# The state space's skip term, moved from VectorE to GpSimd and TensorE

## The chip, the cores and the metric

The kernel runs on one core of one Trainium2 chip. The metric is the device time of one execution in microseconds. The time before is the median of three runs: 669.13 us (666.74 to 673.25).

## The reference

The input x has 16 images of 64 channels and 32x32 points. Four blocks follow one another, each `x = x + block(groupnorm(x))`: a selective state space (Mamba) layer over the 1024 points of an image, a 3x3 convolution with a pointwise one, an attention over the points, and a shifted bilinear sampling with a pointwise convolution. The change lies in the first block:

```python
xz = x @ W_in.T                      # xs, z = the two halves of xz
xs = silu(causal_conv4(xs) + conv_b)
dt = softplus(...); deltaA = exp(dt * A); deltaBx = dt * B * xs
h[t] = deltaA[t] * h[t-1] + deltaBx[t]      # state of 2 for each channel
ys[t] = sum_n h[t, n] * C[t, n]
y = ys + xs * D_param                # the skip term
y = y * silu(z)                      # the gate
out = y @ W_out.T                    # then a layer norm over the 64 channels
```

So the projected output is `W_out (ys * silu(z)) + W_out (D * xs * silu(z))`.

## The kernel before

Two images share the 128 partitions (64 channels each), so the work is eight pairs of [128, 1024], and in the state space each pair is two halves of 512 points. A half has the number n = 2p + h. There is no scheduler: each engine has its own program written out by hand, and semaphores tie them together. Every engine takes its instructions strictly in the order written.

**Input stage (to about 56 us).** VectorE takes the statistics of each pair (L501) and adds the convolution's taps (`taps`, L522, three instructions a pair). GpSimd normalises a pair into G (`normal`, L1336), adds the layer norm's bias to X (`add_bias`, L1341) and makes the inverse deviations of four batches of statistics (`power`; the last batch is IN_D, for pairs 6 and 7). TensorE projects G to xs and z (L1544, L1551). ScalarE applies silu: z to ZS (`siluz_done`), xs after the taps to XS, which is the tile RA (`silux_done`).

**State space.** TensorE, VectorE, ScalarE and GpSimd each run one `turn` a half. In the turn of half n:

- TensorE: `dt` of half n+2 (L1594), `project_out` of half n-1 (L1612: W_out times tY), `variance` of half n-1 (L1618, the mean of the squares that ScalarE makes of L1612's result), `states` of half n+1 (L1601, four matmuls: two for B, two for C). All are f32 matmuls of 128x512.
- VectorE: `inputs` (L590), `scan` (L598, twice), `outputs` (L605, the product with C), `skip` (L610), `soft` of half n+2 (L582), then `norm` (L616) and `residual0` (L621) of half n-1.
- ScalarE: `square` of half n-1 (L1052), the four steps of the softplus of half n+2 (L1004 to L1016), `inverse_sd` of half n-1 (L1058, L1059), `grow` of half n+1 (L1045 twice), the logarithm for half n+2 (L1038), and sums of an earlier half (L1076).
- GpSimd: `soft` of a half (L1379, L1380, L1382) and `output` of a half (L1388 adds the two states' parts, L1389 multiplies by the gate into tY, `y_done`), in turn. `output` waits for `hc_done`, which `skip` sets.

The result of `project_out` stands in bank 5 of PSUM, and is squared, normalised and read by the residual there; so the next `project_out` waits for `blk0_done` of the half before, which L621 sets. The last output (half 15) is VectorE's own (`output_last`, L628, L629) and goes to bank 7.

The tile EX holds [128, 2048]: its first half is tR (the inverse deviation), its second is tY. The tile R (12 x 1024 columns) serves the attention's operands later; in the first block most of it is free. In the attention, two rows of each operand stack hold -1: VectorE sets those of the first stack at its start (L516), GpSimd those of the others (`minus`, L1478).

SP's queue issues the loads, then zeroes parts of eight DRAM planes, then waits for the second block's data moves (`moves`, L422).

Of the kernel before, what the change touches and what calls it, by code (L numbers as in the profile page):

```python
# [23 lines left out]
F32 = mybir.dt.float32  # L24
# [87 lines left out]
def build(nc, x, pack, out):  # L112
    with ExitStack() as ctx:
# [104 lines left out]
        TMP = RB[:, PAIRS * L:2 * PAIRS * L]  # L218
        G = [TMP[:, b * L:(b + 1) * L] for b in range(2)]
        AC = [TMP[:, (2 + b) * L:(3 + b) * L] for b in range(2)]  # L220

# [105 lines left out]
        def picture(p):  # L327
# [5 lines left out]
            dt_mm b_mm c_mm o_mm v_mm e_done dta_read u_done dt_read nd_done ln_done dt_done dtx_done  # L333
            b_read da_done scan_done c_read hc_done y_done y_last sq_done r_done normed0 blk0_done sums_done
            g1_ready ua_done ub_first ub_done shifted_even shifted_odd moved_even moved_odd conv_mm y1_done w1_mm x1_done
# [14 lines left out]
        def _(sp):  # L350
# [31 lines left out]
            for t in SCRATCH:  # L382
                body = t[HEAD:HEAD + P * PLANE, :].rearrange("(p m) o -> p (m o)", p=P)
                sp.dma_start(body[:, GAP:PLANE], ZERO[:, 0:GAP]).then_inc(s["gaps_zero"], 16)
                sp.dma_start(t[0:HEAD, :].rearrange("m o -> o m"), ZERO[0:1, 0:HEAD]).then_inc(s["gaps_zero"], 16)
                sp.dma_start(t[HEAD + P * PLANE:NPLANE, :].rearrange("m o -> o m"), ZERO[0:1, 0:64])\
                    .then_inc(s["gaps_zero"], 16)

            def plane(p):
# [60 lines left out]
        def _(v):  # L450
# [63 lines left out]
            link(v.memset(ONE, 1.0))  # L514
            for par in range(2):
                i = v.memset(stack(0, par, 1)[96:98, :].bitcast(F32), -1.0)  # L516
            i.then_inc(s["minus_done"], 1)
            def taps(p, b):
# [87 lines left out]

            def skip(p, h):
                n = 2 * p + h
                v.wait_ge(s["c_read"], n + 1)
                v.scalar_tensor_tensor(tA[h][0], half(XS, p, h), col("dpar"), tA[h][0], ALU.mult, ALU.add)\  # L610
                    .then_inc(s["hc_done"], 1)

            def norm(p, h):
# [10 lines left out]
            def output_last():  # L624

                v.wait_ge(s["hc_done"], 2 * PAIRS)
                v.wait_ge(s["o_mm"], 2 * PAIRS - 2)
# [3 lines left out]
            def turn(p, h, lead=True, lag=True, tail=False):  # L631
# [3 lines left out]
                outputs(p, h)  # L635
                skip(p, h)
                if tail:
# [340 lines left out]
        def _(a):  # L978
# [53 lines left out]
            a.wait_ge(s["setup_done"], 1)  # L1032

            def soft_log(p, h):
                n = 2 * p + h
# [62 lines left out]
            soft_log(0, 1)  # L1098
            grow(0, 0)
            turn(0, 0, lag=False)  # L1100
            turn(0, 1)
# [222 lines left out]
        def _(g):  # L1324
# [14 lines left out]
            def add_bias(p):  # L1339
                g.wait_ge(s["g_ready"], p + 1)  # L1340
                g.tensor_scalar(X[:, p, :], X[:, p, :], 1.0, col("lnb"), ALU.mult, ALU.add).then_inc(s["xb_done"], 1)  # L1341

            g.memset(ZERO, 0.0).then_inc(s["zero_set"], 1)
            power(IN_A, 0, 1)
# [11 lines left out]
            add_bias(2)  # L1356
            normal(4)
            power(IN_D, 6, PAIRS)
            add_bias(3)
            normal(5)  # L1360
            add_bias(4)
            g.wait_ge(s["coef_ready"], IN_D + 1)
            normal(6)
# [20 lines left out]
            def output(p, h):  # L1384
                n = 2 * p + h
                g.wait_ge(s["hc_done"], n + 1)
                need(g, s["o_mm"], n - 1)
                link(g.tensor_tensor(tY[h], tA[h][0], tA[h][1], ALU.add))  # L1388
                g.tensor_tensor(tY[h], tY[h], half(ZS, p, h), ALU.mult).then_inc(s["y_done"], 1)  # L1389

            g.wait_ge(s["silux_done"], PAIRS)
            g.wait_ge(s["siluz_done"], PAIRS)
            soft(0, 0)
            soft(0, 1)
            output(0, 0)
            soft(1, 0)
# [22 lines left out]
            for p in range(5):  # L1419
                g1(p)  # L1420


# [41 lines left out]
            def gather(p):  # L1464
# [10 lines left out]
            def minus(b):  # L1475

                for par in range(2):
                    g.memset(stack(b, par, 1)[96:98, :].bitcast(F32), -1.0).then_inc(s["minus_done"], 1)  # L1478
                    need(g, s["minus_done"], 2 * b + par)

# [47 lines left out]
        def _(t):  # L1528
# [75 lines left out]
            def project_out(p, h):  # L1604
                n = 2 * p + h
                if isinstance(p, int) and (p, h) == (PAIRS - 1, 1):
                    t.wait_ge(s["y_last"], 1)
# [294 lines left out]
            for p in range(1, PAIRS):  # L1902
                turn1(p, extras.get(p, {}))
            t.wait_ge(s["minus_done"], 1)
            t.wait_ge(s["x1_done"], 2 * PAIRS - 2)
            attend(0, 0, lag=False, first=True)
            t.wait_ge(s["minus_done"], 5)
            for p in range(1, PAIRS - 1):
# [119 lines left out]
```

## Time and profile before

| what | value |
|---|---|
| median of 3 runs | 669.13 us (666.74 to 673.25) |
| profiled execution, its own time | 670.69 us |
| its span in the profile | 668.7 us, 8799 instructions |
| mean granted TensorE clock | 0.99 |
| busy: TensorE | 610.2 us (91%) |
| busy: VectorE | 520.9 us (78%) |
| busy: GpSimd | 396.4 us (59%) |
| busy: ScalarE | 387.1 us (58%) |

The span is the time between the first and the last instruction of the profiled execution; the execution's own time lies around it and is 2.0 us longer. Busy shares are over the whole span, which has four blocks with different limits, so a stage has to be read by itself. In the timelines a row has the start and the duration in us, the engine, the line, the operation, what it writes and reads with shapes, the number of instructions, and in brackets how long the engine stood idle before it and what ended that. Instructions are pipelined: the next may start before the duration of the last is over. PE is TensorE, DVE VectorE, ACT ScalarE, POOL GpSimd. A TensorE row "x2" is one f32 matmul, which runs as two records.

### The profile page before, as it was taken

The page shows a single profiled execution, that of the slowest core. Times are in us where ns is not written, and L with a number is a line of the kernel's source. Part 1 is how long each engine was busy: PE and PEld are TensorE (multiplying, and loading weights), DVE is VectorE, ACT ScalarE, POOL GpSimd, SP SyncE. Part 2 cuts the span into 40 slices and gives each one's busy share as a digit, 9 for nine tenths or more (in the row PEclk, how much of TensorE's full clock was granted, in tenths as well). Part 3 has the DMA queues.
Part 4 walks back from the last instruction along what each step waited for, and adds up shares of the span by engine and source line. Part 5 has one row for each costly group of instructions (what it writes and reads, how often), then busy time and mean ns, then how long its engine had stood idle before and what let it go on. Part 6 is the DMA issues. An engine that isn't in the chain of part 4 may idle for free.

```text
span 668.7 us, 8799 instructions
## 1 busy us (share of the span) xinstructions
PE 610.2 (91%) x2926; PEld 257.9 (39%) x2926; DVE 520.9 (78%) x840; ACT 387.1 (58%) x696; POOL 396.4 (59%) x251
## 2 busy tenths in 40 slices
PE   7888588888878999999999999999999999999987
PEld 6436233332245233223444434334444344433324
DVE  6996889999983448878868878698887988866662
ACT  2478289999854533306468485574755846557400
POOL 2563477888831213011995959759488395898710
PEclk9999799999999999999999999989999999999989
DMA  9700000000003548340403003040040310003663
GB/s 333 278 1 1 0 0 0 0 0 0 0 2 75 138 108 196 73 96 0 95 1 86 9 5 90 0 96 0 34 95 0 99 30 34 0 35 109 204 224 126
DMA packets 19798, 44.74 MB, mean 67 GB/s; under 512 B 5160, under 2 KB 5288, under 8 KB 19632
## 3 DMA queue, kind: packets, MB, share of 16 engines
q1 hardware_dynamic: 17040, 35.11, 18.1%
q10 hardware_dynamic: 1440, 4.55, 2.8%
q0 software_dynamic: 1280, 4.60, 2.4%
q8 instruction: 22, 0.36, 0.2%
q14 instruction: 16, 0.13, 0.1%
HBM read 10.42 MB, written 13.02 MB: 35 GB/s over the span
## 4 chain that ended last, share of the span: by engine, by line
PE 56%; DVE 26%; issue 8%; ACT 5%; POOL 3%; DMA 0%; DVEq 0%; POOLq 0%; ACTq 0%
PE PS L1805 14%; PE PS L1792 10%; PE PS L1770 7%; PE PS L1678 6%; DVE SM L765 5%; DVE RB L522 4%; PE PS L1937 3%; PE PS L1759 3%; PE PS L1687 2%; DVE RB L598 2%; DVE PS L590 2%; DVE RB L605 1%; DVE SM L501 1%; PE PS L1557 1%; DVE RB L794 1%
## 5 line engine op out<-in xcount | busy, mean ns | idle before, releaser
L765 DVE TENSOR_REDUCE SM<-PS 128x1 f32<-128x512 f32 x256 | 164.4, 683 | 50.2 <-PE PS L1770 50.0
L1202 ACT ACTIVATE RB<-PS 128x512 f32<-128x512 f32 x256 | 138.9, 595 | 89.6 <-PE PS L1792 87.4
L1451 POOL TENSOR_TENSOR RB<-RB 128x1024 f32<-128x1024 f32 x60 | 141.4, 2376 | 15.6 <-DVE RB L908 10.0
L1792 PE MATMUL PS<-R 98*128 98x512 f32 x256 | 96.3, 453 | 5.7 <-ACT RB L1202 5.6
L1770 PE MATMUL PS<-R 96*128 96x512 f32 x256 | 87.5, 412 | 5.1 <-DVE SM L765 4.5
L1805 PE MATMUL PS<-RB 128*64 128x512 f32 x320 | 85.6, 616 | 0.3 <-ACT RA L1218 0.2
L1792 PEld LDWEIGHTS PS<-R 98*128 98x128 f32 x256 | 39.6, 189 | 87.4 <-ACT RB L1202 52.3
L1601 PE MATMUL PS<-RA,W 128*128 (+1 forms) x128 | 61.2, 620 | 8.3 <-DVE RB L598 8.1
L1770 PEld LDWEIGHTS PS<-R 96*128 96x128 f32 x256 | 48.0, 190 | 36.7 <-DVE SM L765 22.6
L1451 POOL TENSOR_TENSOR EX<-EX,RB 128x1024 f32<-128x1024 f32 x24 | 56.4, 2371 | 2.1 <-issue 1.2
L1805 PE MATMUL PS<-RB,RA 128*64 128x512 f32 x192 | 52.6, 627 | 0.2 <-ACT RA L1218 0.2
L1439 POOL TENSOR_TENSOR WS<-RA,WS 128x512 fp32r<-128x512 f32 x12 | 19.5, 1631 | 50.3 <-ACT WS L1176 40.2
L1678 PE MATMUL PS<-RB,WC 128*64 128x512 f32 x168 | 41.1, 606 | 0.9 <-DVE RB L713 0.9
L1601 PEld LDWEIGHTS PS<-RA,W 128*128 128x128 f32 x128 | 23.9, 196 | 42.9 <-issue 26.3
L598 DVE TENSOR_TENSOR_SCAN RB<-RB,PS 128x512 f32<-128x512 f32 x32 | 38.3, 1238 | 0.6
L1140 ACT ACTIVATE RB<-X,SM 64x1024 f32<-64x1024 f32 x15 | 18.5, 1243 | 26.9 <-PE PS L1678 15.5
L1388 POOL TENSOR_TENSOR EX<-RB 128x512 f32<-128x512 f32 x15 | 19.2, 1277 | 23.8 <-DVE RB L610 23.8
L501 DVE BATCH_NORM_STATS2 SM<-X 128x6 f32<-128x512 f32 x48 | 31.6, 683 | 1.3 <-DMA X<-x 1.0
L1208 ACT ACTIVATE R<-PS 2x512 fp32r<-2x512 f32 x32 | 17.2, 582 | 24.5 <-PE PS L1782 24.4
L522 DVE SCALAR_TENSOR_TENSOR RB<-PS,W,RB 128x1023 f32<-128x1023 f32 (+2 forms) x24 | 30.6, 1279 | 0.7
L1379 POOL TENSOR_TENSOR RB<-RB 128x512 f32<-128x512 f32 x16 | 20.4, 1273 | 15.7 <-ACT RB L1038 15.7
L1416 POOL TENSOR_SCALAR RB<-X,SM 128x1024 f32<-128x1024 f32 x8 | 10.1, 1270 | 30.7 <-DVE SM L705 17.7
(212 smaller groups left out, 1039.0 us busy)
## 6 DMA issues: line engine op xcount, KB each, us to landing
R<-WS SPq DMA_DIRECT2D x72, 128.0 KB, 2.4
planes<-R SPq DMA_DIRECT2D x8, 528.0 KB
X<-x SPq DMA_DIRECT2D x8, 512.0 KB, 8.0
RB<-RB SPq DMA_DIRECT2D x32, 128.0 KB, 4.1
RB<-RB ACTq DMA_DIRECT2D x14, 280.5 KB, 3.7
out<-X SPq DMA_DIRECT2D x7, 512.0 KB
planes<-RA SPq DMA_DIRECT2D x6, 544.5 KB, 3.3
R<-R SPq DMA_DIRECT2D x20, 128.0 KB, 2.5
```

Source lines behind the costliest of these rows:

```text
L501: return v.bn_stats(BST[:, p, h, :], half(X, p, h))
L522: i = v.scalar_tensor_tensor(AC[b][:, j:L], xp[:, 0:L - j], col("cw%d" % (3 - j)), AC[b][:, j:L], ALU.mult, ALU.add)
L598: i = v.tensor_tensor_scan(tB[h][j], tA[h][j], bank(1 + j), first, ALU.mult, ALU.add)
L765: v.tensor_reduce(MX[:, par, tile, h:h + 1], bank(2 + h), AX.X, ALU.max)\
L1202: act(slot[:, h * HALF:(h + 1) * HALF], bank(4 + h), ACT.Exp).then_inc(s["p_ready"], 1)
L1379: link(g.tensor_tensor(tM[h], tM[h], tU[h], ALU.add))
L1451: i = g.tensor_tensor(out, out, PT[j % SLOTS][par], ALU.add)
L1601: i = mm(bank(1 + 2 * o + j), mat("bc%d" % (2 * o + j)), half(XS, p, h))
L1678: i = mm(conv_out(k, h), WC[:, 3 * k + dx, :], u[:, y, dx:dx + WW], start=(k == 0 and dx == 0), stop=(k == 1 and dx == 2))
L1770: mm(bank(2 + h), stack(b, par, 0)[0:96, tile * P:(tile + 1) * P], stack(b, par, 1)[0:96, h * HALF:(h + 1) * HALF]).then_inc(s["s_mm"], 1)
L1792: mm(bank(4 + h), stack(b, par, 1)[0:98, j * P:(j + 1) * P], stack(b, par, 0)[0:98, h * HALF:(h + 1) * HALF]).then_inc(s["t_mm"], 1)
L1805: i = mm(PS[par * C:(par + 1) * C, h, :], V[b][:, j, par * C:(par + 1) * C], PT[j % SLOTS][par][:, h * HALF:(h + 1) * HALF], start=(j == 0 ...
```

## The change

In the order of the diff below: SP, VectorE, ScalarE, GpSimd, TensorE. The skip term leaves VectorE. GpSimd multiplies XS and ZS of each pair in the input stage (`skipped`, eight times [128, 1024], into the two halves of EX in turn); SP moves each product from EX to XZ (behind the zeroing of the planes), which lies in columns 4L to 12L of R. ScalarE scales W_out's rows by D once (`skip_weights`, behind the first `grow`), into the place of the weights "winx", which are no longer needed. `project_out` becomes two matmuls into one accumulation: the scaled weights with XZ, then W_out with tY. `output` on GpSimd waits for `c_read` (L605) in place of `hc_done`. The rows of -1 of the first stack, which overlap XZ, are set by GpSimd after the fifth normalisation of the second block.

```diff
+        XZ = R[:, 4 * L:12 * L].bitcast(F32).rearrange("p (a n) -> p a n", a=PAIRS)
+        WOD = mat("winx")
...
+            for p in range(PAIRS):
+                sp.wait_ge(s["xzp_done"], p + 1)
+                sp.dma_start(XZ[:, p, :], EX[:, p % 2 * L:(p % 2 + 1) * L]).then_inc(s["xz_odd" if p % 2 else "xz_even"], 16)
...
-            for par in range(2):
-                i = v.memset(stack(0, par, 1)[96:98, :].bitcast(F32), -1.0)
-            i.then_inc(s["minus_done"], 1)
...
-            def skip(p, h):
-                n = 2 * p + h
-                v.wait_ge(s["c_read"], n + 1)
-                v.scalar_tensor_tensor(tA[h][0], half(XS, p, h), col("dpar"), tA[h][0], ALU.mult, ALU.add)\
-                    .then_inc(s["hc_done"], 1)
...
                 outputs(p, h)
-                skip(p, h)
...
+            def skip_weights():
+                a.wait_ge(s["wout_done"], 1)
+                a.wait_ge(s["xz_mm"], 2 * PAIRS)
+                a.wait_ge(s["xz_even"], 64)
+                act(WOD, mat("wout"), ACT.Identity, scale=col("dpar")).then_inc(s["wod_done"], 1)
...
+            def skipped(p):
+                g.wait_ge(s["silux_done"], p + 1)
+                g.wait_ge(s["siluz_done"], p + 1)
+                need(g, s["xz_odd" if p % 2 else "xz_even"], 16 * (p // 2))
+                g.tensor_tensor(EX[:, p % 2 * L:(p % 2 + 1) * L], XS[:, p, :], ZS[:, p, :], ALU.mult).then_inc(s["xzp_done"], 1)
...
             normal(4)
+            skipped(0)
             power(IN_D, 6, PAIRS)
             add_bias(3)
             normal(5)
             add_bias(4)
+            skipped(1)
             g.wait_ge(s["coef_ready"], IN_D + 1)
             normal(6)
...
-                g.wait_ge(s["hc_done"], n + 1)
+                g.wait_ge(s["c_read"], n + 1)
...
+            for p in range(2, 7):
+                skipped(p)
             soft(0, 0)
             soft(0, 1)
+            skipped(7)
+            g.wait_ge(s["xz_odd"], 64)
             output(0, 0)
...
             for p in range(5):
                 g1(p)
+            g.wait_ge(s["g1_ready"], 5)
+            minus(0)
...
             def project_out(p, h):
                 n = 2 * p + h
+                last = isinstance(p, int) and (p, h) == (PAIRS - 1, 1)
+                if last:
                     t.wait_ge(s["dt_read"], 2 * PAIRS)
+                else:
+                    need(t, s["blk0_done"], n)
+                mm(product(p, h), WOD, half(XZ, p, h), start=True, stop=False)
+                if last:
+                    t.wait_ge(s["y_last"], 1)
                 else:
                     t.wait_ge(s["y_done"], n + 1)
-                    need(t, s["blk0_done"], n)
-                mm(product(p, h), mat("wout"), tY[h]).then_inc(s["o_mm"], 1)
+                mm(product(p, h), mat("wout"), tY[h], start=False, stop=True).then_inc(s["o_mm"], 1)
...
-            t.wait_ge(s["wout_done"], 1)
+            t.wait_ge(s["wod_done"], 1)
+            t.wait_ge(s["xz_even"], 64)
             turn(0, 1)
+            t.wait_ge(s["xz_odd"], 64)
             with t.Fori(1, PAIRS - 1) as p:
```

On TensorE, the first turn of the loop's body reads so before (the ISA and register rows are waits and addresses for the pair that the loop is at; L1594 is `dt`, L1612 `project_out`, L1618 `variance`, L1601 `states`):

```order
L1594 ISA
L1594 MATMUL PS<-RA,WDT 128x512
L1610 ISA
L100 REGISTER_ALU
L1612 MATMUL PS<-EX,W 128x512
L1618 MATMUL PS<-RB,W 128x512
L100 ISA
L1601 ISA
L1601 MATMUL PS<-RA,W 128x512 x4
```

and so now (L1614 is `dt`, L1631 the new matmul from R, L1636 the projection of tY, L1642 `variance`, L1621 `states`):

```order
L1614 ISA
L1614 MATMUL PS<-RA,WDT 128x512
L100 ISA
L1631 ISA
L1631 MATMUL PS<-R,W 128x512
L1635 REGISTER_ALU
L1636 MATMUL PS<-EX,W 128x512
L1642 MATMUL PS<-RB,W 128x512
L100 ISA
L1621 ISA
L1621 MATMUL PS<-RA,W 128x512 x4
```

The new matmul stands between `dt` and the projection of tY; the wait for the residual of the half before now stands ahead of the new matmul, the wait for y behind it.

On GpSimd, between the last biases of the input stage and the first output of the state space, before (L1371 makes start addresses, L1379 to L1382 are `soft`, L1388 and L1389 `output`):

```order
L1341 TENSOR_SCALAR X<-X,W 128x1024 x2
L1371 IOTA SM 128x1
L1371 IOTA SM 64x1 x2
L1379 TENSOR_TENSOR RB<-RB 128x512
L1380 TENSOR_TENSOR RB<-RB 128x512
L1382 TENSOR_TENSOR RB<-RB,RA 128x512
L1379 TENSOR_TENSOR RB<-RB 128x512
L1380 TENSOR_TENSOR RB<-RB 128x512
L1382 TENSOR_TENSOR RB<-RB,RA 128x512
L1388 TENSOR_TENSOR EX<-RB 128x512
L1389 TENSOR_TENSOR EX<-EX,RB 128x512
```

and now (L1352 is `skipped`):

```order
L1345 TENSOR_SCALAR X<-X,W 128x1024 x2
L1384 IOTA SM 128x1
L1384 IOTA SM 64x1 x2
L1352 TENSOR_TENSOR EX<-RA,RB 128x1024 x5
L1392 TENSOR_TENSOR RB<-RB 128x512
L1393 TENSOR_TENSOR RB<-RB 128x512
L1395 TENSOR_TENSOR RB<-RB,RA 128x512
L1392 TENSOR_TENSOR RB<-RB 128x512
L1393 TENSOR_TENSOR RB<-RB 128x512
L1395 TENSOR_TENSOR RB<-RB,RA 128x512
L1352 TENSOR_TENSOR EX<-RA,RB 128x1024
L1401 TENSOR_TENSOR EX<-RB 128x512
```

Five products stand ahead of the first softplus parts and one ahead of the first output; the other two lie further up among the normalisations.

## Rows read from the trace of the kernel before

**Rows 1.** One pair of the loop: stretch, length, busy us of each engine, granted clock, DMA.
```profile
102.99:118.80 15.81, 13.45 (x30) 4.82 (x28) 15.02 (x17) 14.19 (x30) 12.67 (x11) 1.00 0.00 0
```

**Rows 2.** Timeline of VectorE, one half of the loop from the readout on.
```profile
122.42 1.22 DVE L605 TENSOR_TENSOR RB<-PS,RB 128x1024 f32<-128x1024 f32 x1
123.79 0.75 DVE L610 SCALAR_TENSOR_TENSOR RB<-RA,W,RB 128x512 f32<-128x512 f32 x1
124.46 0.68 DVE L582 SCALAR_TENSOR_TENSOR RB<-PS,RB 128x512 f32<-128x512 f32 x1
...
126.08 0.75 DVE L621 SCALAR_TENSOR_TENSOR X<-PS,W,X 128x512 f32 x1 [0.16 <-DVE PS L616]
```

**Rows 3.** Timeline of TensorE, two halves of the loop.
```profile
118.24 1.02 PE L1594 MATMUL PS<-RA,WDT 128*128 x2
119.77 1.12 PE L1612 MATMUL PS<-EX,W 128*128 128x512 f32 x2 [0.51 <-POOL EX L1389]
121.58 1.13 PE L1618 MATMUL PS<-RB,W 128*128 128x512 f32 x2 [0.69 <-ACT RB L1052]
122.54 3.70 PE L1601 MATMUL PS<-RA,W 128*128 x8
126.08 1.02 PE L1594 MATMUL PS<-RA,WDT 128*128 x2
127.48 1.13 PE L1612 MATMUL PS<-EX,W 128*128 128x512 f32 x2 [0.38 <-POOL EX L1389]
129.37 1.12 PE L1618 MATMUL PS<-RB,W 128*128 128x512 f32 x2 [0.77 <-ACT RB L1052]
130.52 3.70 PE L1601 MATMUL PS<-RA,W 128*128 x8
```

**Rows 4.** Timeline of TensorE at the first projection of an output.
```profile
79.72 1.02 PE L1594 MATMUL PS<-RA,WDT 128*128 128x512 f32 x2
80.58 1.02 PE L1612 MATMUL PS<-EX,W 128*128 128x512 f32 x2
82.29 1.13 PE L1618 MATMUL PS<-RB,W 128*128 128x512 f32 x2 [0.69 <-ACT RB L1052]
```

**Rows 5.** Timeline of ScalarE in the half of rows 2.
```profile
120.93 0.60 ACT L1052 ACTIVATE RB<-PS 128x512 f32<-128x512 f32 x1 [0.82 <-PE PS L1612]
...
124.56 0.63 ACT L1059 ACTIVATE EX<-EX 128x512 f32<-128x512 f32 x1
```

**Rows 6.** The page's costliest groups: count, busy us, mean ns, idle before.
```profile
L1451 POOL TENSOR_TENSOR EX<-EX,RB 128x1024 f32<-128x1024 f32 x24 | 56.4, 2371 | 2.1 <-issue 1.2
```

**Rows 7.** Timelines of GpSimd and TensorE around the end of the input stage.
```profile
38.79 1.20 POOL L1336 TENSOR_SCALAR RB<-X,SM 128x1024 f32<-128x1024 f32 x1
...
60.73 1.26 POOL L1379 TENSOR_TENSOR RB<-RB 128x512 f32<-128x512 f32 x1 [14.60 <-ACT RB L1038]
...
76.32 1.26 POOL L1388 TENSOR_TENSOR EX<-RB 128x512 f32<-128x512 f32 x1 [7.68 <-DVE RB L610]
77.67 1.27 POOL L1389 TENSOR_TENSOR EX<-EX,RB 128x512 f32<-128x512 f32 x1
...
42.79 1.96 PE L1544 MATMUL PS<-RB,W 128*128 128x512 f32 x4 [0.24 <-DVE RB L522]
```

**Rows 8.** Transfers: landing times of L1127's moves (280.5 KB); the page's issues by size.
```profile
DMA to landing us min/median/max: 3.1/3.7/5.0
...
RB<-RB ACTq DMA_DIRECT2D x14, 280.5 KB, 3.7
...
X<-x SPq DMA_DIRECT2D x8, 512.0 KB, 8.0
```

**Rows 9.** Timeline of VectorE, the first instruction of its first turn.
```profile
70.61 1.22 DVE L590 TENSOR_TENSOR PS<-PS,RB 128x1024 f32<-128x1024 f32 x1
```

**Rows 10.** Timeline of GpSimd behind the fifth normalisation of the second block.
```profile
247.59 1.20 POOL L1426 TENSOR_SCALAR RB<-X,SM 128x1024 f32<-128x1024 f32 x1 [19.18 <-DVE SM L489]
```

**Rows 11.** Timelines of TensorE and VectorE at the end of the state space.
```profile
182.90 1.12 PE L1612 MATMUL PS<-EX,W 128*128 128x512 f32 x2 [1.28 <-POOL EX L1389]
...
194.76 0.69 DVE L628 TENSOR_TENSOR EX<-RB 128x512 f32<-128x512 f32 x1
```

More of the change, by code:

```diff
@@ L333, in build @@
             dt_mm b_mm c_mm o_mm v_mm e_done dta_read u_done dt_read nd_done ln_done dt_done dtx_done
-            b_read da_done scan_done c_read hc_done y_done y_last sq_done r_done normed0 blk0_done sums_done
+            b_read da_done scan_done c_read xzp_done xz_even xz_odd wod_done y_done y_last sq_done r_done normed0 blk0_done sums_done
             g1_ready ua_done ub_first ub_done shifted_even shifted_odd moved_even moved_odd conv_mm y1_done w1_mm x1_done
@@ L624, in output_last @@
             def output_last():
-                v.wait_ge(s["hc_done"], 2 * PAIRS)
+                v.wait_ge(s["c_read"], 2 * PAIRS)
                 v.wait_ge(s["o_mm"], 2 * PAIRS - 2)
@@ L1099, in _ @@
             grow(0, 0)
+            skip_weights()
             turn(0, 0, lag=False)
@@ L1341, in add_bias @@
                 g.tensor_scalar(X[:, p, :], X[:, p, :], 1.0, col("lnb"), ALU.mult, ALU.add).then_inc(s["xb_done"], 1)
+            def skipped(p):
+                g.wait_ge(s["silux_done"], p + 1)
+                g.wait_ge(s["siluz_done"], p + 1)
+                need(g, s["xz_odd" if p % 2 else "xz_even"], 16 * (p // 2))
+                g.tensor_tensor(EX[:, p % 2 * L:(p % 2 + 1) * L], XS[:, p, :], ZS[:, p, :], ALU.mult)                    .then_inc(s["xzp_done"], 1)
             g.memset(ZERO, 0.0).then_inc(s["zero_set"], 1)
@@ L1420, in _, with minus @@
                 g1(p)
+            def minus(b):
+                for par in range(2):
+                    g.memset(stack(b, par, 1)[96:98, :].bitcast(F32), -1.0).then_inc(s["minus_done"], 1)
+                    need(g, s["minus_done"], 2 * b + par + 1)
+            g.wait_ge(s["g1_ready"], 5)
+            minus(0)
             def normed(q):
@@ L1473, in gather @@
                         .then_inc(gathered[p], 16)
[L1475 to L1479, printed above, removed]
             g.wait_ge(s["coef_ready"], GN2A + 1)
@@ L1605, in project_out @@
                 n = 2 * p + h
-                if isinstance(p, int) and (p, h) == (PAIRS - 1, 1):
-                    t.wait_ge(s["y_last"], 1)
+                last = isinstance(p, int) and (p, h) == (PAIRS - 1, 1)
+                if last:
                     t.wait_ge(s["dt_read"], 2 * PAIRS)
                 else:
+                    need(t, s["blk0_done"], n)
[3 more added lines that the diff above has]
+                else:
                     t.wait_ge(s["y_done"], n + 1)
-                    need(t, s["blk0_done"], n)
-                mm(product(p, h), mat("wout"), tY[h]).then_inc(s["o_mm"], 1)
+                mm(product(p, h), mat("wout"), tY[h], start=False, stop=True).then_inc(s["o_mm"], 1)
             def variance(p, h):
@@ L1903, in _ @@
                 turn1(p, extras.get(p, {}))
-            t.wait_ge(s["minus_done"], 1)
+            t.wait_ge(s["minus_done"], 2)
             t.wait_ge(s["x1_done"], 2 * PAIRS - 2)
             attend(0, 0, lag=False, first=True)
-            t.wait_ge(s["minus_done"], 5)
+            t.wait_ge(s["minus_done"], 6)
             for p in range(1, PAIRS - 1):
```

## The prediction

> **What bounds the kernel now.** The table by stage first: the change lives in the first block, the selective state space, whose loop runs from 71 us [rows 9] to a few us past its last output at 195 [rows 11]; nothing behind it is touched but two small memsets. One pair of that loop [rows 1] takes 15.81 us, or 7.905 us a half. VectorE is busy 15.02 of it, ScalarE 14.19, TensorE 13.45, GpSimd 12.67, at a granted clock of 1.00. So VectorE is the bound and the other three are close behind; that closeness is the whole question. The chain of waits over the same stretch agrees: it runs mostly along VectorE's product, scan and readout, with GpSimd's output and one round over TensorE in between. Then the timelines, engine by engine. VectorE's rows [rows 2] show no gap over 0.16 us. TensorE [rows 3] has three waits a half: before L1612 for GpSimd's y (0.51, 0.38), before L1618 for ScalarE's square (0.69, 0.77), and in one half of the pair 0.19 us more between L1618 and the states (1.15 against 0.96), for VectorE's scan.
>
> **What leaves VectorE.** L610 goes. The next instruction, L582, starts 2.04 us after L605 starts [rows 2]; without the skip it could start about 1.26 after (L605's 1.22 and an issue gap). So 0.78 us of each half leaves VectorE, 12.5 us in sixteen halves. That would be the gain if VectorE stayed the bound: 7.905 - 0.78 = 7.12 a half.
>
> **What comes to TensorE.** Each half gets one more 128x512 f32 matmul (the D-scaled projection of the product), placed before the wait for y. Its price: L1594 and L1612 back to back start 0.86 us apart (79.72, 80.58 in [rows 4]). Now the turn of TensorE with this matmul in it, if it waits for nothing but its own round trip to ScalarE: L1594 0.86, new matmul 0.86, L1612 to L1618 1.71 [rows 4] (it is 1.81 in [rows 3], where L1612 starts from idle), L1618 to the states 0.96, the four state matmuls 3.54 (122.54 to 126.08). Sum 7.93 us. In the other half L1612 to L1618 takes 1.89 against 1.81, 0.08 more, so 8.01; mean 7.97. The wait for the square stays inside, since the new matmul stands ahead of L1612 and not between L1612 and L1618. So the matmul eats the wait for y and 0.4 us more, and TensorE takes over as the bound at 7.97 against 7.905. This is the main term.
>
> A second ring has the same length. From L1612's start (119.77) over the square (120.93), ScalarE's queue to the inverse deviation (124.56 plus 0.63), the norm and the residual L621 (ends 126.83) are 7.06 us [rows 2, 3, 5]; the new matmul needs that residual, about 0.1 us for the signal, then 0.86 to the next L1612, less 0.10 for the start from idle: 7.92. VectorE's freed time doesn't shorten it: L621 starts 0.89 us after the inverse deviation lands, with only the norm and its 0.16 us signal between.
>
> **The start of the loop.** The first L1612 is at 80.58 directly behind L1594 [rows 4]; with the new matmul between, 81.44, if y is there. GpSimd must first make the eight products, 2.37 us each by the nearest row, the 128x1024 additions into EX of the third block [rows 6]. Product 0 falls where GpSimd waits for the last statistics. Product 1 pushes pair 6's normalisation from 38.79 to 41.16, done 42.36; its projection starts at 42.79 and waits for VectorE's taps [rows 7], so 0.43 us of cover is left (bounds: nothing, or up to 2.37 if the cover were not there). Products 2 to 6 fall into GpSimd's 14.60 us wait before 60.73, that is from 46.13, at worst 2.37 later, 48.50. Each product leaves through one of two EX halves by a 512 KB transfer of duration d, so products 4 and 6 wait for transfers 2 and 4. Product 2 ends at 50.87, product 4 at 53.24 + d, product 6 at 55.61 + 2d, both first softplus parts 7.91 later (60.73 to 68.64, where the 7.68 us wait before 76.32 begins [rows 7]), product 7 2.37 later, its transfer d, and the first y 2.62 later (76.32 to 78.94): 68.51 + 3d. The nearest row for d is a 280.5 KB move between partitions, 3.1 to 5.0 us, median 3.7 [rows 8]. With 3.7, y is ready at 79.6, 1.8 us before it is wanted. The first VectorE product at 70.61 [rows 9] needs the first softplus at 55.61 + 7.4 + 3.96 = 67.0, so it is covered too. The limit is d = 4.31.
>
> The added waits stand in the same stretch. ScalarE waits for transfer 6, done at 55.61 + 3d = 66.7, before it scales the weights (128x128, some tenths); behind that on its queue stand the four softplus instructions of the third half, whose result VectorE wants only after three instructions that follow 70.61: covered. TensorE waits for the scaled weights and the even transfers before the turn that begins at 79.72, and for the odd ones (65.89 + 3d = 77.0) before the loop: covered as long as y is.
>
> The Trainium skill, "DMA: Bandwidth & Descriptors", section "Anatomy of one DMA — SWDGE (gpsimd) path", gives a fixed 2.0 us plus the bytes over 436 GB/s; an estimate from it for 512 KB is 3.2 us. By that y would be ready at 78.1 and the rival on the transfer below would fall away. The trace doesn't support so little: half the bytes took 3.7 [rows 8], where the rule makes 2.7, so I keep the row's value.
>
> **The rest.** The eight transfers stand on SP's queue after the zeroing and before the moves of the second block, which need the end of the first: nothing behind them waits. The two memsets of -1 leave VectorE's idle start (nothing gained) and go to GpSimd behind pair 4's normalisation, ahead of a wait of 19.18 us [rows 10]: nothing, some 2 us at most without that cover.
>
> **The end of the loop.** In the last two halves there is no softplus ahead, TensorE waits 1.28 us for y [rows 11], and VectorE's chain decides. There the removed skip does pay: 0.78 in the last half, and in the half before it something between nothing and 0.78, because the norm waits for ScalarE; I take half of it. Together 1.17.
>
> **The sum.** L1612 of the last loop half is 13 halves behind the first: now 182.90 [rows 11], then 81.44 + 13 x 7.97 = 185.05, so 2.15 later. Less 1.17: VectorE's last output L628 (194.76 now) comes 1.0 us later, and everything behind moves with it. The profiled execution took 670.69 us (span 668.7), so 671.7 by its own clock. Its time lies 1.56 above the median of the runs, 669.13; against that median I forecast 670.1. A measurement of this kernel can tell about 1%, 6.7 us, from no change.
>
> **Rivals.**
> (A, the forecast, 0.60) TensorE takes VectorE's place, 7.9 to 8.05 a half: 669 to 671.5.
> (B, 0.10, slower) The transfer takes longer than 4.31 us. The place is the first half: product 7 and its transfer stand ahead of the first output on GpSimd, three transfers in a row count. Price 3 x (d - 4.31): at the move's longest, 5.0, 2.1 us more, 672.2. The only row with 512 KB on that queue is the load from memory, 8.0 us to landing [rows 8]: 11.1 more, 681. It passes 1% from d = 6.2. For it: two EX halves serialise the products. Against it: the load's eight transfers queue behind one another, these don't, and the queue is empty by then.
> (C, 0.14, faster) The new matmul costs half because it partly overlaps its neighbours, 0.43: 7.54 a half and a first L1612 at 81.01. Then 81.01 + 13 x 7.54 = 179.0, less 1.17: 5.0 us gained, 664.1. For it: TensorE's records are busy only 13.45 of 15.81. Against it: L1594 and L1612 at 0.86 are already back to back. The far end is ScalarE's own 14.19 a pair, 7.10 a half: 81.44 + 13 x 7.10 less 1.17 is 10.3 earlier, 659.
> (D, 0.16, slower but small) The two rings, both near 7.95, add up: the new matmul waits for the residual, then loads its weights and starts from idle (0.10 to 0.2). At 8.2 a half: 81.44 + 106.6 = 188.0, 5.1 later, less 1.17: 4.0, so 673.1. For it: VectorE's freed time doesn't reach either ring.
>
> The range holds A and most of D, and C down to its price: 665.0 to 674.5 leaves out the far half of C and the costly end of B and D, under 2 in 10. A alone: 668 to 672.5. Faster by over 1% needs under 7.4 a half: 0.05. Slower by over 1% needs B beyond 6.2 us or D far beyond 8.2: 0.09. Within 1%: 0.86.
>
> **What would show it.** Right: VectorE shows gaps of about 0.8 us a half in the loop, most of them waiting for ScalarE's u or the inverse deviation; TensorE has no wait for GpSimd's y left, only that for the square; the L1612 of successive halves stand 7.9 to 8.05 apart. C is right if they stand near 7.5. B is right if the first output on GpSimd starts after 78.8 behind a transfer. D is right if the new matmul is preceded by a wait for the residual. The forecast is wrong if the loop's half falls below 7.7 or rises above 8.15, or if the input stage ends later than 70.6 on VectorE.

## The result, and the profile after

The changed kernel took 679.19 us (median of 4 executions, 674.76 to 681.50) beside 667.93 for the kernel before, a ratio of 1.0113 (95% interval 1.0062 to 1.0163). A later comparison gave 677.24 (10 executions, 674.31 to 680.99) beside 670.92, 1.0074 (1.0028 to 1.0120). So it is slower by about 1%; the forecast was 670.1, and its range ended at 674.5. The two differences, 11.3 and 6.3 us, are themselves 5 us apart; the traces account for about 6.

The profiled execution, the fastest of its four, took 674.76 us with a span of 673.0, 4.3 more than the span of 668.7 before. To see where, follow five marks through the timelines, in us from the span's start: VectorE's first product of its first turn (L590 before, L593 after), the first output projection on TensorE (L1612, L1636), the one 12 halves later, VectorE's last output (L628, L625), and the first 64x1024 instruction behind the state space (L833, L829).

| | first turn | first projection | 12 halves later | last output | next block |
|---|---|---|---|---|---|
| before | 70.61 | 80.58 | 174.90 | 194.76 | 208.79 |
| after | 73.34 | 85.05 | 182.18 | 200.90 | 215.04 |
| later by | 2.73 | 4.47 | 7.28 | 6.14 | 6.25 |

Two losses, then, one ahead of the loop and one in it, and a small gain at its end; together they make the next block 6.25 us late, so these losses lie in the stage that the change touches. Behind it this execution was 1.95 us quicker than that of before, which is no more than two executions of the changed kernel differ there (below). First the loop, by the window of one pair (columns as in [rows 1], which it answers):

```profile
99.11:115.27 16.16, 14.79 (x33) 5.61 (x32) 13.80 (x14) 14.27 (x29) 12.54 (x11) 1.00 0.00 0
```

VectorE fell from 15.02 to 13.80 and TensorE rose from 13.45 to 14.79, as an exchange of work should show; yet the pair takes 16.16 instead of 15.81, and now no engine is busy in more than 92% of it. Then not an engine sets the pace but a ring of waits. Here it is, once round: TensorE's timeline (answers [rows 3]; L1631 is the added matmul, L1636 the projection of y), then VectorE's (answers [rows 2]) and ScalarE's (answers [rows 5]).

```profile
99.11 1.02 PE L1614 MATMUL PS<-RA,WDT 128*128 x2
100.13 1.12 PE L1631 MATMUL PS<-R,W 128*128 x2
101.09 1.02 PE L1636 MATMUL PS<-EX,W 128*128 128x512 f32 x2
102.80 1.12 PE L1642 MATMUL PS<-RB,W 128*128 128x512 f32 x2 [0.69 <-ACT RB L1055]
103.76 3.61 PE L1621 MATMUL PS<-RA,W 128*128 x8
107.21 1.02 PE L1614 MATMUL PS<-RA,WDT 128*128 x2
108.21 1.12 PE L1631 MATMUL PS<-R,W 128*128 x2
109.17 1.02 PE L1636 MATMUL PS<-EX,W 128*128 128x512 f32 x2
```

```profile
105.18 0.69 DVE L585 SCALAR_TENSOR_TENSOR RB<-PS,RB 128x512 f32<-128x512 f32 x1 [0.31 <-ACT PS L1012]
106.45 0.70 DVE L613 TENSOR_TENSOR PS<-PS,EX 128x512 f32<-128x512 f32 x1 [0.57 <-ACT EX L1062]
107.30 0.75 DVE L618 SCALAR_TENSOR_TENSOR X<-PS,W,X 128x512 f32 x1 [0.15 <-DVE PS L613]
```

```profile
102.15 0.60 ACT L1055 ACTIVATE RB<-PS 128x512 f32<-128x512 f32 x1 [0.89 <-PE PS L1636]
102.64 0.68 ACT L1000 ACTIVATE RB<-PS,W 128x512 f32<-128x512 f32 x1
...
104.46 0.69 ACT L1012 ACTIVATE PS<-RB,SM 128x512 f32<-128x512 f32 x1
105.09 0.67 ACT L1061 ACTIVATE EX<-PS,SM 128x512 f32<-128x512 f32 x1
105.79 0.63 ACT L1062 ACTIVATE EX<-EX 128x512 f32<-128x512 f32 x1
```

L1636 at 101.09; its square L1055; four softplus instructions that stand ahead on ScalarE (L1000 to L1012); the inverse deviation L1062, which ends at 106.42; VectorE's norm L613 and residual L618, which ends at 108.05; and at 108.21 the added matmul, which must not write the bank before that residual has read it. L1631 comes 1.00 us behind L1614 instead of the 0.86 of back-to-back matmuls, and L1636 0.96 behind it. The ring is 8.08 us, and so is the half: (182.18 - 85.05) / 12 = 8.09, against 7.86 before. In the turn behind the loop, where no `dt` stands ahead of the added matmul, its row names the wait:

```profile
189.28 1.12 PE L1631 MATMUL PS<-R,W 128*128 128x512 f32 x2 [0.75 <-DVE X L618]
```

Now the stage ahead of the loop. VectorE's timeline before, then VectorE's now in the input stage and at the small instructions of `shifts`, and GpSimd's now at the same time (L1352 is `skipped`, a product of 128x1024):

```profile
47.52 7.73 DVE L522 SCALAR_TENSOR_TENSOR RB<-PS,W,RB 128x1023 f32<-128x1023 f32 x6
55.17 0.22 DVE L561 CAST IB<-W 128x128 bf16<-128x128 f32 x1
...
56.56 0.26 DVE L567 TENSOR_SCALAR W<-W,SM 64x64 f32<-64x64 f32 x1
...
67.53 1.12 DVE L653 TENSOR_TENSOR SM<-SM 128x2 f32<-128x2 f32 x1
68.69 0.16 DVE L654 TENSOR_TENSOR SM<-SM 128x2 f32<-128x2 f32 x1
```

```profile
45.90 7.73 DVE L525 SCALAR_TENSOR_TENSOR RB<-PS,W,RB 128x1023 f32<-128x1023 f32 x6
53.55 2.44 DVE L564 CAST IB<-W 128x128 bf16<-128x128 f32 x1
...
57.17 1.91 DVE L570 TENSOR_SCALAR W<-W,SM 64x64 f32<-64x64 f32 x1
...
68.16 1.12 DVE L649 TENSOR_TENSOR SM<-SM 128x2 f32<-128x2 f32 x1
69.32 2.27 DVE L650 TENSOR_TENSOR SM<-SM 128x2 f32<-128x2 f32 x1
...
73.34 1.23 DVE L593 TENSOR_TENSOR PS<-PS,RB 128x1024 f32<-128x1024 f32 x1
```

```profile
51.21 4.69 POOL L1352 TENSOR_TENSOR EX<-RA,RB 128x1024 f32<-128x1024 f32 x2 [0.77 <-DMA R<-EX]
56.68 2.34 POOL L1352 TENSOR_TENSOR EX<-RA,RB 128x1024 f32<-128x1024 f32 x1 [0.78 <-DMA R<-EX]
61.37 1.26 POOL L1392 TENSOR_TENSOR RB<-RB 128x512 f32<-128x512 f32 x1 [2.34 <-ACT RB L1041]
...
67.98 1.28 POOL L1395 TENSOR_TENSOR RB<-RB,RA 128x512 f32<-128x512 f32 x1
69.22 2.34 POOL L1352 TENSOR_TENSOR EX<-RA,RB 128x1024 f32<-128x1024 f32 x1
78.33 1.26 POOL L1401 TENSOR_TENSOR EX<-RB 128x512 f32<-128x512 f32 x1 [6.77 <-DVE RB L608]
```

Compare the ends. L564 ends at 55.99, GpSimd's pair of products at 55.90; L570 at 59.08, the product at 59.02; L650, on two columns, lasts 2.27 us and ends at 71.59, product 7 at 71.56. The same forms took 0.22, 0.26 and 0.16 us before (VectorE's L561, L567, L654). Each of these three is held until GpSimd's product is through. The Trainium skill, "SBUF — State Buffer", section "SBUF: two separate sides", states such a rule: an instruction of VectorE that runs in a two-port mode, or that has two inputs in SBUF while GpSimd's reads SBUF, wants the same port pair as GpSimd's; whoever starts first has it for the whole instruction, and the other blocks fully. The trace agrees, with ends 0.03 to 0.09 us apart; which of the two conditions L564 and L570 met, no run here shows. Not every instruction of VectorE is held: the taps, which have one of their inputs in PSUM, took 7.73 us for six beside the products (L525), as before without them (L522).

GpSimd itself was not late: ahead of its first softplus part at 61.37 it had waited 2.34 us for ScalarE, and ScalarE had waited 3.15 us for VectorE's softplus half at 59.81, the first one behind the held instructions.

The transfers cost little: GpSimd waited for them twice, 0.77 and 0.78 us (above), the first output at 78.33 waited for VectorE, and the transfers' view says (answers [rows 8]):

```profile
DMA to landing us min/median/max: 2.9/2.9/3.1
```

### The profile page after: what moved, and what is told of

Its sections match the earlier page's. It is cut to its first block, busy times and chain, and to the rows that moved or that the text cites. A ratio compares the mean times of both kernels' runs of the same rounds, so it can differ in the third digit from the quotient of the medians.

```text
span 673.0 us, 8868 instructions
## 1 busy us (share of the span) xinstructions
PE 620.1 (92%) x2958; PEld 264.4 (39%) x2958; DVE 514.7 (76%) x822; ACT 387.4 (58%) x697; POOL 417.2 (62%) x261
## 4 chain that ended last, share of the span: by engine, by line
PE 69%; DVE 22%; ACT 5%; issue 3%; DMA 0%; DVEq 0%; ACTq 0%
PE PS L1831 14%; PE PS L1818 9%; PE PS L1621 8%; PE PS L1796 7%; PE PS L1704 6%; DVE SM L761 5%; DVE RB L525 4%; PE PS L1963 3%; PE PS L1785 3%; PE PS L1631 3%; PE PS L1642 3%; PE PS L1713 2%; PE PS L1636 2%; PE PS L1614 2%; DVE SM L507 1%
## 5 line engine op out<-in xcount | busy, mean ns | idle before, releaser
L1621 PE MATMUL PS<-RA,W 128*128 (+1 forms) x128 | 60.7, 618 | 8.0 <-DVE RB L601 8.0
L1621 PEld LDWEIGHTS PS<-RA,W 128*128 128x128 f32 x128 | 24.7, 198 | 40.1 <-issue 25.5
L525 DVE SCALAR_TENSOR_TENSOR RB<-PS,W,RB 128x1023 f32<-128x1023 f32 (+2 forms) x24 | 30.6, 1280 | 0.7
## 6 DMA issues: line engine op xcount, KB each, us to landing
RB<-RB ACTq DMA_DIRECT2D x14, 280.5 KB, 4.1
```

The costliest lines, as they stand in the source:

```text
L525: i = v.scalar_tensor_tensor(AC[b][:, j:L], xp[:, 0:L - j], col("cw%d" % (3 - j)), AC[b][:, j:L], ALU.mult, ALU.add)
L1621: i = mm(bank(1 + 2 * o + j), mat("bc%d" % (2 * o + j)), half(XS, p, h))
```

## The experiments

The marks of all runs, in us; "half" is the time from the first projection to the one 12 halves later, over 12. The first four experiments below were timed once each, beside 668.99 us for the kernel before: their marks carry the argument, not these times. The later ones stand beside 670.34 or 670.92 us for the kernel before.

| | first turn | first projection | half | last output | next block | span |
|---|---|---|---|---|---|---|
| before | 70.61 | 80.58 | 7.86 | 194.76 | 208.79 | 668.7 |
| after | 73.34 | 85.05 | 8.09 | 200.90 | 215.04 | 673.0 |
| after, again | 72.69 | 83.71 | 8.09 | 199.55 | 213.69 | 675.5 |
| thin products | 69.19 | 81.11 | 8.09 | 196.86 | 211.00 | 669.0 |
| no added matmul | 78.34 | 88.78 | 7.52 | 197.14 | 211.24 | 668.4 |
| two banks | 73.02 | 84.80 | 7.95 | 198.31 | 213.03 | 672.5 |
| products alone | 73.14 | 82.66 | 7.85 | 196.62 | 210.72 | 668.0 |
| order | 75.68 | 86.71 | 7.37 | 193.33 | 207.61 | 666.5 |
| late shifts | 65.40 | 77.26 | 8.32 | 195.75 | 209.90 | 671.7 |
| before, late shifts | 63.01 | 71.41 | 7.87 | 186.10 | 200.14 | 662.3 |
| order, late shifts | 66.03 | 77.92 | 7.37 | 184.64 | 198.94 | 657.8 |
| before, both | 63.42 | 71.91 | 7.78 | 185.49 | 199.52 | 664.0 |
| second product late | 74.89 | 85.74 | 8.09 | 201.50 | 215.63 | 677.5 |
| all that helped | 67.67 | 77.80 | 7.37 | 184.50 | 198.79 | 656.7 |

**Thin products.** GpSimd's products on 16 of 1024 columns; most of the skip term is left out.

```diff
-                g.tensor_tensor(EX[:, p % 2 * L:(p % 2 + 1) * L], XS[:, p, :], ZS[:, p, :], ALU.mult)
+                g.tensor_tensor(EX[:, p % 2 * L:p % 2 * L + 16], XS[:, p, 0:16], ZS[:, p, 0:16], ALU.mult)
```

> GpSimd's eight products take 16 columns of 1024, so most of the skip term is left out; transfers, waits, weights and the added matmul stay. If GpSimd's long products hold VectorE's small SBUF operations off (2.44 us for a 128x128 cast that took 0.22, 1.91 for L570, 2.27 for L650), these fall to 0.2 to 0.3 us (L650 at most to 1.3, the softplus parts being still beside it) and VectorE's first turn starts at 69 to 71 us in place of 73.3; the loop stays at 8.05 to 8.12 us a half. If the transfers or the waits set the start, nothing moves.

670.81 us. Transfers, scaled weights and the added matmul are all there, and VectorE's timeline reads:

```profile
53.79 0.22 DVE L564 CAST IB<-W 128x128 bf16<-128x128 f32 x1
...
55.19 0.25 DVE L570 TENSOR_SCALAR W<-W,SM 64x64 f32<-64x64 f32 x1
...
66.13 1.11 DVE L649 TENSOR_TENSOR SM<-SM 128x2 f32<-128x2 f32 x1
67.28 0.16 DVE L650 TENSOR_TENSOR SM<-SM 128x2 f32<-128x2 f32 x1
...
69.19 1.22 DVE L593 TENSOR_TENSOR PS<-PS,RB 128x1024 f32<-128x1024 f32 x1
```

The three held instructions are short again, and the first turn comes 4.15 us earlier at nearly the same opening (L564 at 53.79 and 53.55). L649 stays at 1.11: it was held before too (L653, 1.12), by softplus parts of 512 columns. The half does not move from 8.09, so the two losses are separate.

**Products alone.** Products, transfers and scaled weights stay; VectorE keeps its skip, and the added matmul is left out of the chain, so the products are computed for nothing.

```diff
+                skip(p, h)
...
-                mm(product(p, h), WOD, half(XZ, p, h), start=True, stop=False)
```

> The products, their transfers and the scaled weights alone: VectorE keeps the skip and TensorE has one matmul in the projection. If the products' hold on VectorE is a cost of its own, VectorE's first turn is at 72.5 to 74 us as in the changed kernel, the loop is at 7.85 to 7.92 us a half as before, and VectorE's last output comes 2 to 4 us later than the 194.8 of before. If the start was late for another reason, its first turn is at 70 to 71.

669.76 us. The loop is that of before (7.85), and the start is late: 2.08 us at the first projection, with an opening 1.4 us quicker than that of the execution before. VectorE's last output comes 1.86 us later, just short of what was expected. The products cost at the start, and nowhere else.

**No added matmul.** The skip term is left out altogether; its products are still made.

```diff
-                mm(product(p, h), WOD, half(XZ, p, h), start=True, stop=False)
-                mm(product(p, h), mat("wout"), tY[h], start=False, stop=True).then_inc(s["o_mm"], 1)
+                mm(product(p, h), mat("wout"), tY[h], start=True, stop=True).then_inc(s["o_mm"], 1)
```

> The added matmul is left out, so the skip term is missing from the result; products, transfers and waits stay. If the added matmul and the wait ahead of it make the loop, its half falls from 8.09 to 7.1 to 7.6 us. VectorE's first turn stays at 73 us, since it doesn't depend on the matmul. If instead the loop is long for another reason (GpSimd, the late start), it stays above 7.85.

670.3 us. The half falls to 7.52, so the matmul with its wait is worth 0.57 of each. The start of this execution was 5 us late, against what was expected: 1.7 us came with the first projections of the input stage, at a granted clock of 0.50 from 10 to 15 us (0.90 after), the rest between 30 and 42 us, half of it where GpSimd's second product held VectorE's L495 for 2.10 us (0.43 after). The edit touches neither, so this start says nothing of it; the hold on L495 is a cost of the products that comes in some executions.

**Two banks.** Products and variances of successive halves alternate between two PSUM banks, so that the added matmul waits for the inverse deviation of the half before and not for its residual. The variance, which now shares a bank with the result that the residual reads, waits for that instead (the diff below leaves these lines out).

```diff
-            return bank(7 if isinstance(p, int) and (p, h) == (PAIRS - 1, 1) else 5)
+            return bank(7 if isinstance(p, int) and (p, h) == (PAIRS - 1, 1) else 5 + h)
...
-                    need(t, s["blk0_done"], n)
+                    need(t, s["r_done"], n)
```

> Products and variances alternate between two PSUM banks, so the added matmul waits for the inverse deviation of the half before and no longer for its residual. If the residual's ring adds to TensorE's own turn, L1631's wait for VectorE goes and the half falls from 8.09 to 7.87 to 7.97. If TensorE's own turn is the limit, it stays at 8.05 to 8.12. The start of the loop is as in the changed kernel.

674.37 us. TensorE's timeline (L1618 is the next step's projection here, L1635 the added matmul, L1640 that of y):

```profile
106.81 1.02 PE L1618 MATMUL PS<-RA,WDT 128*128 x2
107.67 1.02 PE L1635 MATMUL PS<-R,W 128*128 x2
108.53 1.02 PE L1640 MATMUL PS<-EX,W 128*128 128x512 f32 x2
110.23 1.12 PE L1647 MATMUL PS<-RB,W 128*128 128x512 f32 x2 [0.69 <-ACT RB L1059]
```

The wait for the residual is gone, the three matmuls stand 0.86 apart, and the half is 7.95. It is TensorE's own turn, the wait for the square included, that sets it. From the first projection to VectorE's last output it takes 113.51 us, against 115.85 after and 114.18 before: the ring costs 2.34 us, and without it the change would have gained 0.7 in the loop.

**Order.** ScalarE takes the inverse deviation, VectorE norm and residual ahead of the softplus; TensorE takes the next step's projection between the output projection and the variance, where it waited for the square. The diff shows TensorE's part.

```diff
             def turn(p, h, lead=True, lag=True):
-                if lead:
-                    dt(p + 1, h)
                 if lag:
                     project_out(*before(p, h))
+                if lead:
+                    dt(p + 1, h)
+                if lag:
                     variance(*before(p, h))
```

> Three orders in the turn are changed and nothing else: ScalarE takes the inverse deviation ahead of the softplus, VectorE takes norm and residual ahead of the softplus' half, TensorE takes the next step's projection between the output projection and the variance. Theory of the ring (the matmul waits for the residual of the half before, so the ring output projection, square, inverse deviation, norm, residual, new matmul sets the loop at 8.09 us a half): the inverse deviation and the residual come 1 to 2 us earlier, the wait ahead of the new matmul goes, and the half falls to about 7.4 us, near what the other engines need: 9 us less, 666 us. Rival (TensorE's own turn of 7.97 us is the bound, as in the prediction): the half stays at 7.8 to 8.0 and the time at 672 to 675. Second rival (the softplus, now behind, comes late for VectorE's product): the half rises above 8.1, 676 us or more.

666.14 us (10 executions; ratio to before 0.9938, 0.9908 to 0.9967). The half is 7.37, as the ring's theory said, though this execution's first projection came 1.66 us later than the changed kernel's (L495 held again, 2.37 us). In the half of TensorE's timeline below (L1615 the next step's projection, L1643 the variance) no wait is left; the halves beside it have about 0.3 us of them. The window of two halves shows what the prediction had expected of the change, TensorE as the bound, at 14.61 of 14.98:

```profile
100.44 1.02 PE L1632 MATMUL PS<-R,W 128*128 x2
101.30 1.02 PE L1637 MATMUL PS<-EX,W 128*128 128x512 f32 x2
102.16 1.02 PE L1615 MATMUL PS<-RA,WDT 128*128 x2
103.01 1.12 PE L1643 MATMUL PS<-RB,W 128*128 128x512 f32 x2
104.12 3.70 PE L1622 MATMUL PS<-RA,W 128*128 x8
107.66 1.02 PE L1632 MATMUL PS<-R,W 128*128 x2
```

```profile
95.48:110.46 14.98, 14.61 (x34) 5.70 (x33) 13.87 (x16) 14.33 (x28) 13.04 (x11) 1.00 0.00 0
```

**Late shifts, in the changed kernel and in the one before.** VectorE's `shifts` moves to where it waits behind the loop.

```diff
             soft(0, 1)
-            shifts()
             turn(0, 0, lag=False)
...
+            shifts()
             for p in range(4):
```

> The change with VectorE's 18 small instructions on the shifts moved from ahead of its first turn to the place behind the loop where it waits some 8.8 us. Theory (the small instructions, seven of them held 1.1 to 2.3 us by GpSimd's, stand between the last softplus half and the first turn): the first turn starts at 66 to 67 us instead of 73.34, when ScalarE's decay is ready, the first output projection comes 5 to 7 us earlier, and the moved work hides in the wait: 668 to 670 us. Rival (the start of the loop is held by the products on GpSimd and not by the small instructions): the first turn starts earlier, but the first output on GpSimd stays within 1 us of 78.3 and the time at 674 to 676.

> The kernel before with the same move of the shifts. Theory (a cost that the kernel before has as well, 6.4 us from 63.5 to 70.5): its first turn starts at 65 to 67 us instead of 70.61, and the time falls by 3 to 5 us, to about 664 to 666. If the first output then waits for GpSimd's softplus parts of the second pair, less: 1 to 3 us.

Before: 663.16 us (10 executions; ratio 0.9904, 0.9857 to 0.9950), with the first turn at 63.01 and the loop unchanged; that is 7.2 us less, more than the 3 to 5 expected. After: 672.6 us (10 executions; ratio 1.0031, 0.9998 to 1.0064), between what the theory and its rival gave. (The changed kernel's trace has twenty instructions on the shifts, five of which took 1.12 to 2.27 us.) The first turn did come at 65.40, but GpSimd's first output then waited for product 7's transfer, and TensorE, idle meanwhile, began the loop at the lower of its two levels of clock: a matmul took 2.07 us instead of 1.02. GpSimd's row, TensorE's, and the windows (the last columns are granted clock, DMA share and GB/s):

```profile
74.60 1.26 POOL L1401 TENSOR_TENSOR EX<-RB 128x512 f32<-128x512 f32 x1 [2.98 <-DMA R<-EX]
```

```profile
77.26 2.07 PE L1636 MATMUL PS<-EX,W 128*128 128x512 f32 x2 [2.79 <-POOL EX L1402]
```

```profile
75.00:80.00 5.00, 2.07 (x2) 0.50 (x2) 1.12 (x1) 0.63 (x2) 4.76 (x5) 0.68 0.01 2
80.00:85.00 5.00, 4.98 (x8) 2.19 (x9) 2.00 (x3) 4.93 (x9) 3.61 (x3) 0.63 0.01 2
```

The first half of that loop took 10.66 us, the others 8.10. Here is the place of the prediction's rival on the transfer; it decides only once VectorE no longer comes later.

**Both edits, in either kernel.**

> The change with both edits, the three orders of the turn and the late shifts. If the two are independent, as the theories of the ring and of the start say, the gains add: about 15 us less than the changed kernel, 660 us, and so faster than the kernel before by over 1%. If the ring's edit gains nothing, 668.

> The kernel before with the late shifts and the same three orders of the turn as in the run of the changed kernel with both. Theory (before the change VectorE is the bound of the loop at 15.0 of 15.8 us a pair, and no order of other engines' work shortens that): the half stays at 7.85 to 7.9 us, the time at 662 to 665 as with the late shifts alone; then the change itself is worth having once the loop's order fits it (660). Rival (the orders shorten the loop before as well): 7.6 us a half or less, 658 to 660, and the change is worth nothing even in the better order.

After: 660.02 us (4 executions; 0.9866, 0.9793 to 0.9939). Before: 663.32 us (4; 0.9848, 0.9758 to 0.9938), its half at 7.78: VectorE is busy 15.09 us of a window of 15.80 there, and the orders took no more than 0.09 off the 7.87 that the late shifts left. In the loop the exchange of work is worth much now: from the first projection to the last output 106.72 us, against 113.58 before with both. At the start it costs most of that back, 77.92 against 71.91 at the first projection, because products and transfers stand in the way: VectorE's first turn comes 2.61 us later, and GpSimd's first output waited 2.99 us for a transfer. The next block begins 0.6 us earlier, 198.94 against 199.52.

**The changed kernel again, and its second product late.** `skipped(1)` moves from between the normalisations to the five behind them.

```diff
             add_bias(4)
-            skipped(1)
...
-            for p in range(2, 7):
+            for p in range(1, 7):
                 skipped(p)
```

> The changed kernel once more, for its spread on the chip of the other runs of this call. Theory (its opening falls into one of two courses, by whether VectorE's 128x2 instruction on the statistics meets GpSimd's second product): times from 674 to 682, with a step of 4 to 6 us between its executions. Rival (the executions at 681 were chance): all within 674 to 677.

> The change with the second product moved from ahead of the last statistics to the five products behind the normalisations, so that it can't hold VectorE's 128x2 instruction on the statistics (0.43 us in the changed kernel's trace, 2.1 to 2.4 in two others, with TensorE idle behind it and its clock down). Theory: that instruction takes 0.2 us, the opening is the quick one each time, and the median falls by 2 to 4 us against the changed kernel's; the batch of products ends 2.4 us later, about where GpSimd waits anyway. Rival (the opening's spread has nothing to do with the products, or the later batch costs as much): same median within 1.5 us.

Neither theory held. The second run of the changed kernel spread evenly from 674.31 to 680.99, without a step. With the product late VectorE's L495 took 0.43 us, but the batch ended at 60.99 instead of 59.02, GpSimd's first softplus part began at 62.91 instead of 61.37, and the median was 679.69 us (4 executions). Its next block began only 0.59 us later than after (215.63 and 215.04), though its span is 4.5 longer. The rest lies in later blocks that the edit doesn't touch, in falls of the granted clock that one execution has and another hasn't. The same window of the changed kernel, of its second run, and of this one:

```profile
540.00:565.00 25.00, 25.00 (x115) 11.56 (x114) 20.46 (x39) 13.46 (x25) 24.61 (x11) 1.00 0.08 17
```

```profile
540.00:565.00 25.00, 25.00 (x101) 11.52 (x100) 18.57 (x36) 9.88 (x19) 21.51 (x11) 0.83 0.02 6
```

```profile
540.00:565.00 25.00, 24.99 (x93) 11.89 (x92) 18.41 (x35) 9.76 (x18) 21.49 (x10) 0.80 0.10 22
```

In finer windows the fall is one to the lower level: 0.50 for some 10 us from 540 on in this run, 1.00 behind it. TensorE is busy all through it; its idle time before that was 1.20 us, up to 538.02. The changed kernel's first trace has the same 1.20 us, up to 537.44, and no fall. Over the fourteen traces of the table the span less the mark "next block" runs from 457.2 to 464.5 us. What sets the falls was not tried.

**All that helped**, in the changed kernel: the order, the late shifts, the second product late, and product 7 between the two softplus parts on GpSimd.

```diff
             soft(0, 0)
+            skipped(7)
             soft(0, 1)
-            skipped(7)
```

> All edits that helped, in the changed kernel: the late shifts, the three orders of the turn, the second product late, and the eighth product and its transfer between the first two softplus parts on GpSimd instead of behind both, since the first output waited 3.7 us for it in the run with both edits. If the first output then waits for VectorE's readout alone, it comes 2 to 3 us earlier: 656 to 658 us, faster than the kernel before by 2%. If the second softplus part, 2.4 us later, holds the second turn instead: 660, as with both edits.

658.18 us (4 executions), 0.9788 (0.9705 to 0.9872) of before: faster than both kernels. More than half of it would have been had without the change (663.32). The first output came at 75.14, after a wait of 1.23 us for the transfer (2.99 with the two edits alone; the 3.7 of the expectation is TensorE's wait for GpSimd), and the first projection at 77.80, hardly earlier than with the two edits alone (77.92); the next block begins 0.7 us ahead of the kernel before with both edits (198.79, 199.52). Whether the 5 us between their medians are more than the later blocks' spread is open.

## Why the prediction was wrong, by its own steps

**Right.** The matmul's price: L1631 and L1636 stand 0.86 us apart where nothing waits (84.19, 85.05). TensorE's own turn: forecast 7.97, and 7.95 in the run with two banks, where it is the bound. The end of the loop: forecast 1.17 gained; from the projection of half 13 (190.24 after, 182.90 before) to the last output is 10.66 us against 11.86, 1.20. That it fits so closely is partly luck: the last half gave its 0.79 as forecast, but the half before gave 0.20, where 0.39 was taken, and the other 0.22 is that the projection itself, held by the ring, stands later behind VectorE's first product. The transfers: at 2.9 us well below the limit of 4.31 and below the 3.7 of the sum; the 3.2 that the prediction set aside was nearer. The two memsets: no run tries them by themselves.

**The second ring (mis-sized).** The prediction made it 7.92 and therefore no longer than TensorE's turn; it is 8.08. Of its terms, projection to end of residual came as forecast (6.96, that is 7.06 less the 0.10 of a start from idle). But "about 0.1 us for the signal, then 0.86" was 0.16 and 0.96: a matmul that waits starts from idle, and the prediction took that 0.10 off the projection without adding it to the matmul that now waits in its place. 0.16 us decided which ring sets the pace: rival D's mechanism, with 8.09 for its 8.2. To the projection of half 13 the forecast had 1.3 us for the loop (13 x 0.10), and it was 2.87 (190.24 - 85.05 = 105.19, against 102.32).

**The start of the loop (failed).** "Products 2 to 6 fall into GpSimd's 14.60 us wait" was true, and "so it is covered too" was not. The step asked whether GpSimd and the transfers would deliver in time, and they did; it never asked what VectorE was doing while GpSimd worked where it used to wait. The rows for it stood in the trace of before, in the small instructions at 1.1 to 1.2 us beside softplus parts (L653 above). The first projection, forecast 0.86 later, came 4.47 later: 2.73 by VectorE's first turn (4.15 by the run with thin products; the execution before had a slow opening, with L561 at 55.17, against 53.45 and 53.87 in two later runs of the kernel before with other edits), 0.86 by the matmul, and 0.87 by the eight state matmuls (6.34 us against 5.47) at a lower clock (granted 0.50 against 0.68 from 75 to 80 us). That last part is not shown to be the change's: they took 6.55 with thin products and 5.49 with the second product late.

**The sum.** Forecast 0.86 + 1.29 - 1.17 = 1.0 at the last output; measured 4.47 + 2.87 - 1.20 = 6.14. No rival held the cost of the start, and D alone ended at 673.1, so the range was too narrow above. The prediction's own sign for it, an input stage that ends later than 70.6 on VectorE, did appear (73.34), and so did D's, the wait for the residual.

## What to carry to other kernels

When work moves to an engine that was waiting, price what runs beside it: instructions of VectorE that take many times their usual time and end with one of GpSimd's are held, and a few of them on the path cost microseconds, however small they are. When an engine is freed, walk every ring of waits that passes it with the start-from-idle and signal added at each wait; two rings within 0.2 us of each other are not a forecast of the shorter one. A change that only exchanges the bound may need the order of the loop changed with it, and then the same order must be tried without the change.

## What was not expected of the hardware

An instruction of VectorE on 128x2 elements took 0.16 us free and 2.27 us beside a 128x1024 product on GpSimd (L650, with thin products and without). A 512 KB move inside SBUF landed in 2.9 us, less than the 3.7 of the 280.5 KB moves between partitions [rows 8]. And executions of one kernel on one chip differed by up to 10 us (666.63 to 676.54 over 13 of the kernel before); two traces of the changed kernel place 3.9 of their difference behind the state space (458.0 and 461.8 us from the next block to the end).
